# Attention inside a two-layer conditioned block on one core: one ring of three PSUM banks, an earlier accumulator copy, output weights prepared on GpSimd, values products ahead of the projection

**Profiler page.** How to read it: one execution, slowest core, us unless ns; L and a number is a source line. 1 busy time by engine, 2 the same in 40 slices (tenths; PEclk the granted TensorE clock), 3 DMA queues, 4 the chain that set the end, 5 groups by cost and what they waited for, 6 DMA issues and landing times. The chain is left out here.

```text
span 1195.9 us, 17664 instructions
## 1 busy us (share of the span) xinstructions
PE 1115.1 (93%) x6816; PEld 713.3 (60%) x6816; DVE 783.6 (66%) x1166; ACT 714.0 (60%) x864; POOL 588.2 (49%) x305
## 2 busy tenths in 40 slices
PE   6999999999999998999989999999999999889997
PEld 5655555555555553788776555555555555439985
DVE  4656665666666678865874556665656666787685
ACT  3166666666666677483245666666666666674543
POOL 2076667667666768000003666765666665621000
PEclk9999999999999999999999999999999999999998
DMA  6000000000000011201002000000000000110100
GB/s 155 18 1 10 10 10 10 1 10 9 10 1 10 9 29 52 79 1 44 1 1 80 9 2 9 10 10 1 19 3 8 10 1 1 36 71 10 36 1 36
DMA packets 27362, 24.61 MB, mean 21 GB/s; under 512 B 6416, under 2 KB 24720, under 8 KB 27280
## 3 DMA queue, kind: packets, MB, share of 16 engines
q1 hardware_dynamic: 27280, 23.49, 6.4%
HBM read 21.38 MB, written 2.10 MB: 20 GB/s over the span
## 5 line engine op out<-in xcount | busy, mean ns | idle before, releaser
L539 POOL TENSOR_TENSOR acc<-acc,pb 128x1024 f32<-128x1024 f32 x180 | 444.4, 2469 | 174.1 <-ACT pb L1119 159.8
L696 DVE TENSOR_REDUCE mpart<-ps 128x1 f32<-128x512 f32 x512 | 329.3, 685 | 249.1 <-PE ps L1297 246.2
L1119 ACT ACTIVATE pb<-ps 128x1024 f32<-128x1024 f32 x256 | 248.5, 1023 | 224.3 <-PE ps L1327 222.6
L1297 PE MATMUL ps<-pt 64*128 64x512 f32 x1536 | 247.5, 425 | 28.9 <-DVE mpart L696 19.9
L1347 PE MATMUL ps<-pb,vn 128*64 128x512 f32 x1024 | 247.5, 604 | 16.9 <-ACT o_raw L1092 16.9
L1297 PEld LDWEIGHTS ps<-pt 64*128 64x128 f32 x1536 | 132.1, 185 | 181.4 <-issue 156.8
L1078 ACT COPY ps<-mb 128x1024 f32<-128x1024 f32 x222 | 220.1, 1033 | 1.0
L1327 PE MATMUL ps<-pt 64*128 64x512 f32 x1536 | 199.6, 391 | 3.8 <-ACT ps L1078 3.6
L1327 PEld LDWEIGHTS ps<-pt 64*128 64x128 f32 x1536 | 143.6, 184 | 45.6 <-ACT ps L1078 10.6
L1347 PEld LDWEIGHTS ps<-pb,vn 128*64 128x64 f32 x1024 | 63.7, 136 | 130.1 <-issue 96.3
L539 POOL TENSOR_TENSOR acc<-pb 128x1024 f32<-128x1024 f32 x30 | 72.1, 2403 | 134.4 <-ACT pb L1119 134.4
(11 more groups left out here) (158 smaller groups left out, 1599.5 us busy)
## 6 DMA issues: line engine op xcount, KB each, us to landing
wraw<-in_L_cond_W_qkv_dram SPq DMA_DIRECT2D x32, 128.0 KB, 2.2
xs<-in_x_dram SPq DMA_DIRECT2D x4, 512.0 KB, 4.6
wvraw<-in_L_cond_W_qkv_dram SPq DMA_DIRECT2D x16, 128.0 KB, 2.2
Wof<-in_L_cond_W_out_dram SPq DMA_DIRECT2D x2, 1024.0 KB, 5.3
W1s<-in_L_cond_W_dram SPq DMA_DIRECT2D x2, 1024.0 KB, 4.9
W2s<-in_L_cond_W_dram SPq DMA_DIRECT2D x2, 1024.0 KB, 7.2
out_dram<-xs SPq DMA_DIRECT2D x4, 512.0 KB, 2.6
Wm<-in_L_cond_W_mod_dram SPq DMA_DIRECT2D x2, 512.0 KB, 5.9
```

The source lines that it names most:

```text
L539: g_.tensor_tensor(acc[:, c, :, :], other, pb[:, s % 4, :, :], ALU.add).then_inc(presum_done, 1)
L696: v.tensor_reduce(mpart[:, h * TPC + t, kc:kc + 1], ring[bank], AX.X, ALU.max).then_inc(ring_free[bank], 1)
L1119: a.activation(pb[:, s % 4, :, :], st[s % 2], ACT.Exp, scale=DH ** -0.5).then_inc(exp_done, 1)
L1297: i = mm(ring[banks[h]], q[par][hs, qs], k[par][hs, ks], start=(q is qh and k is kh), stop=q is ql)
```

**Old kernel.**

| | before |
|---|---|
| time, median of 3 runs | 1198.69 us (1195.8 to 1199.96) |
| profiled execution: time, span | 1197.77 us, 1195.9 us |
| PE busy, share of the span | 1115.1 us, 93% |
| DVE busy | 783.6 us, 66% |
| ACT busy | 714.0 us, 60% |
| POOL busy | 588.2 us, 49% |
| PE busy in 760 to 820 us, steady pairs | 58.02 us of 60 |
| PE busy in 1000 to 1060 us, last pair of the second row | 50.68 us of 60 |
| TensorE clock granted, mean | 0.991 |

**Task.**

```python
qkv = x @ W_qkv
q, k, v = jnp.split(qkv, 3, axis=-1)          # each reshaped to (B, T, 16 heads, 64)
attn = jnp.einsum('bqhd,bkhd->bhqk', q, k) * DH ** (-0.5)
attn = jax.nn.softmax(attn, axis=-1)
out = jnp.einsum('bhqk,bkhd->bqhd', attn, v).reshape(Bq, Tq, INNER)
return out @ W_out + b_out
...
x = x + g_msa * _attention(_modulate(_layernorm(x), sh_msa, sc_msa), W_qkv, W_out, b_out)
x = x + g_mlp * _ff(_modulate(_layernorm(x), sh_mlp, sc_mlp), W1, b1, W2, b2)
```

**Patch.** One ring of three banks (6, 7 and 5), in turn, now serves maxima, projections and row sums in the pairs; before, maxima had banks 6 and 7 and the others bank 5. In each double step TensorE does `pv` before the projection. ScalarE copies the accumulator ahead of the two exponentials and alternates exponentials and fills. The output weights get a place of their own, are loaded in pair 1, and are gated and split by GpSimd in halves in pairs 1 to 6. The rests OTl of pairs 0 to 6 move from VectorE to GpSimd, and the second `normalise` moves from double step 5 to 4. W1h, xTh and W2h change places; the copy to W2h waits for the output projection's last tile.

```diff
+RING_FIRST, RING_NEXT, RING_MAIN = (3, 4, 0, 1), (0, 1), (0, 1, 2)
+def ring_uses():
+    uses, full, free = {}, [0] * 5, [0] * 5
+    def take(key, banks, signals=True):
+        bank = banks[len(taken) % len(banks)]
+        taken.append(bank)
+        uses.setdefault(key, []).append((bank, full[bank], free[bank]))
+        full[bank] += signals
+        free[bank] += 1
...
+        for p in range(PAIRS):
+            taken = []
+            for d in range(STEP2):
+                for n in (2 * d, 2 * d + 1):
+                    if unit(p, n)[0] < PAIRS:
+                        take_item(b, p, unit(p, n)[1], RING_MAIN)
+                if product_beside(p, d):
+                    take_item(b, p, product_beside(p, d)[1], RING_MAIN)
+                if sums_beside(p, d):
+                    take((b, "sum", sums_beside(p, d)), RING_MAIN, False)
...
-        ring = [ps[:, n, :] for n in (6, 7, 0, 1)]
+        ring = [ps[:, n, :] for n in (6, 7, 5, 0, 1)]
...
 # GpSimd
+            def output_weights(b, n):
+                kind, half = divmod(n, 2)
+                js = slice(half * PAIRS // 2, (half + 1) * PAIRS // 2)
+                if kind == 0:
...
+                    g_.tensor_tensor(Wof[:, js, :], Wof[:, js, :], gates[:, b, 0:1, :].to_broadcast([P, PAIRS // 2, D]),
...
+                    g_.tensor_copy(Woh[:, js, :], Wof[:, js, :]).then_inc(woh_done, 1)
...
+                    g_.tensor_tensor(Wol[:, js, :], Wof[:, js, :], Woh[:, js, :].bitcast(F32),
...
+                        if s == 0 and p > 1:
+                            attention_rest(b, p - 2)
+                        if s == 10 and last:
+                            attention_rest(b, p - 1)
+                        if s == WO_STEP and 0 < p < 7:
+                            output_weights(b, p - 1)
...
 # VectorE
-                        if d == 5 and p > 0 and not last:
-                            normalise(b, p - 1, 1)
...
                         if d == 4 and p > 0 and not last:
                             over_sums(b, p - 1, 1, 1)
+                            normalise(b, p - 1, 1)
...
-                        if p > 0 and d == (5 if last else REST_STEP):
-                            attention_rest(b, p - 1, slice(0, T))
...
 # ScalarE
-                        for s in (2 * d, 2 * d + 1):
-                            exponential(b, p, s)
                         if d == 1 and p > 0:
                             take_output(b, p - 1, 1)
                         if d == 5:
                             take_output(b, p, 0)
                         S = g * STEPS + 2 * d + 2
+                        exponential(b, p, 2 * d)
+                        if d not in (3, 7):
+                            fill(S)
+                        exponential(b, p, 2 * d + 1)
...
                 act.wait_ge(w2f_done, b + 1)
+                act.wait_ge(y_full, b * 24 + 8)
                 a.copy(W2h[:, :, :], W2s[:, :, :]).then_inc(w2h_done, 1)
...
 # TensorE
-                        wanted = product_beside(p, d)
-                        if wanted:
-                            projection(b, wanted[0], wanted[1], slot(None, b, p, wanted[1]))
                         if d > 0:
                             pv(b, p, 2 * d - 2)
                             pv(b, p, 2 * d - 1)
...
+                        wanted = product_beside(p, d)
+                        if wanted:
+                            projection(b, wanted[0], wanted[1], RING[b, p, wanted[1]][0])
```

More of the change, by code:

```diff
@@ L49 @@
 STEP2 = STEPS // 2
[L51 to L55, removed]
 BIAS_STEP = 4
-GATE_STEP = 2
-WO_SPLIT = 3
-WOL_STEP = 4
+WO_STEP = 8
 STAT_STEPS = (1, 3)
 LEAD_STEP = 6
-REST_STEP = 7
 VECTOR_ADDS = 9
@@ L114, in sums_beside, with take_item @@
     return None
[L117 to L126, removed]
+RING_FIRST, RING_NEXT, RING_MAIN = (3, 4, 0, 1), (0, 1), (0, 1, 2)
[7 more added lines that the diff above has]
+        free[bank] += 1
+    def take_item(b, p, item, banks):
+        for _ in range(2 if item[0] == "max" else 1):
+            take((b, p, item), banks)
+    for b in range(B):
+        taken = []
+        for item in PROLOGUE:
+            take_item(b, None, item, RING_NEXT if b else RING_FIRST)
+        for p in range(PAIRS):
+            taken = []
+            for d in range(STEP2):
[6 more added lines that the diff above has]
+                    take((b, "sum", sums_beside(p, d)), RING_MAIN, False)
+        taken = []
+        take((b, "sum", (PAIRS - 1, 1)), (2,), False)
+        uses[b, "end"] = list(free)
+        if b == 0:
+            uses["first"] = [sum(1 for k, v in uses.items() if len(k) == 3 and k[1] is None for u in v if u[0] == n) for n in range(5)]
+    return uses
+RING = ring_uses()
 def wait_alone(eng, sem, value, tick):
@@ L141, in ln_seq @@
     return b * 4 + k + (1 if b < B - 1 else 0)
[L144 to L158, removed]
 def for_pairs(emit):
@@ L223, in dit_kernel @@
         wvh = sb("wvh", [P, KD, 2 * P], F32R)
+        W1h = at("W1h", [P, KD, MLP], F32R, place[0])
         vn1 = sb("vn1", [P, TT, 2 * P])
@@ L226, in dit_kernel @@
         vn = [sb("vn0", [P, TT, 2 * P]), vn1]
-        W2h = at("W2h", [P, MB, D], F32R, place[0])
+        xTh = at("xTh", [P, KD, T], F32R, place[0])
         acc = sb("acc", [P, NC, 2, CH])
@@ L266, in dit_kernel @@
         qrs = at("qrs", [P, TT, H1], F32, k1 + 8192 + 2048)
-        W1h = at("W1h", [P, KD, MLP], F32R, k1 + 16384)
-        Wqvkh = at("Wqvkh", [P, KD * 3 * D], F32R, k1 + 16384)
+        Woh = at("Woh", [P, PAIRS, D], F32R, k1 + 16384)
+        Wof = at("Wof", [P, PAIRS, D], F32, k1 + 24576)
+        Wol = at("Wol", [P, PAIRS, D], F32R, k1 + 24576)
+        W2h = at("W2h", [P, MB, D], F32R, k1 + 16384)
+        Wqvkh = at("Wqvkh", [P, KD * 3 * D], F32R, k1 + 24576)
         QT = at("QT", [P, KD, T], F32, k1 + 16384)
-        xTh = at("xTh", [P, KD, T], F32R, k1 + 24576)
         Y = at("Y", [P, TT, D], F32, k1 + 24576)
@@ L319, in dit_kernel @@
         wv_ld, wvh_done, wv_done = sem("wv_ld"), sem("wvh_done"), sem("wv_done")
-        ring_full = [sem("ring_full0"), sem("ring_full1"), sem("ring_full2"), sem("ring_full3")]
-        ring_free = [sem("ring_free0"), sem("ring_free1"), sem("ring_free2"), sem("ring_free3")]
-        bank5_full, bank5_free = sem("bank5_full"), sem("bank5_free")
+        ring_full = [sem("ring_full0"), sem("ring_full1"), sem("ring_full2"), sem("ring_full3"),
+                     sem("ring_full4")]
+        ring_free = [sem("ring_free0"), sem("ring_free1"), sem("ring_free2"), sem("ring_free3"),
+                     sem("ring_free4")]
         neg_full, sum_full, rec_done = sem("neg_full"), sem("sum_full"), sem("rec_done")
@@ L343, in dit_kernel @@
             sem("qt_full"), sem("qt_done"), sem("ctx_full"), sem("ctx_done"), sem("ya_full"), sem("ya_done"))
[L345 to L351, removed]
         x_v = x.rearrange("b (p t) d -> b p t d", p=P)
@@ L421, in pair @@
                             load_w(b + 1, 0)
-                    else:
+                    if p == 1:
+                        sp.wait_ge(mod_done, MOD_OPS)
                         sp.wait_ge(st_full, (b * PAIRS + p) * STEPS + 1 + ST_CREDIT)
@@ L499, in split_wv, with attention_rest @@
                                  ALU.subtract).then_inc(wv_done, 1)
+            def output_weights(b, n):
+                kind, half = divmod(n, 2)
+                js = slice(half * PAIRS // 2, (half + 1) * PAIRS // 2)
+                if kind == 0:
+                    pool.wait_ge(wo_ld, 16 * (b + 1))
+                    g_.tensor_tensor(Wof[:, js, :], Wof[:, js, :], gates[:, b, 0:1, :].to_broadcast([P, PAIRS // 2, D]),
+                                     ALU.mult).then_inc(wof_done, 1)
+                elif kind == 1:
+                    pool.wait_ge(wof_done, 2 * b + 2)
+                    g_.tensor_copy(Woh[:, js, :], Wof[:, js, :]).then_inc(woh_done, 1)
+                else:
+                    pool.wait_ge(woh_done, 2 * b + 2)
+                    g_.tensor_tensor(Wol[:, js, :], Wof[:, js, :], Woh[:, js, :].bitcast(F32),
+                                     ALU.subtract).then_inc(wol_done, 1)
+            def attention_rest(b, p):
+                pool.wait_ge(oh_done, b * (PAIRS + 1) + p + 1)
+                g_.tensor_tensor(OTl[:, p, :], OT[:, p, :], OTh[:, p, :].bitcast(F32), ALU.subtract).then_inc(ol_done, 1)
             pool.wait_ge(consts, 1)
@@ L648, in over_sums @@
                 g2 = (b * PAIRS + p) * 2 + c
-                before = b * BANK5_B + BANK5["sum", (p, c)]
+                bank, _, before = RING[b, "sum", (p, c)][0]
                 dve.wait_ge(norm_done, g2 + 1)
@@ L652, in over_sums @@
                     dve.wait_ge(sum_full, g2 + 1 + SUM_CREDIT)
-                    v.reciprocal(rec[:, :], small_ps).then_inc(bank5_free, 1)
-                    dve.wait_ge(bank5_free, before + 2)
+                    v.reciprocal(rec[:, :], ring[bank]).then_inc(ring_free[bank], 1)
```

(121 more changed lines are left out.)

28 lines of the change are left out of this document (5 added, 23 removed).

**Effect.** Change in run time: +0.47%.

| | before | after |
|---|---|---|
| time, median of 8 runs each | 1200.09 us | 1205.85 us |
| ratio to before, 95% interval | | 1.0047 [1.0029, 1.0065] |
| span of the profiled execution | 1195.9 us | 1202.7 us |
| PE busy | 1115.1 us | 1114.9 us |
| DVE, ACT, POOL busy | 783.6, 714.0, 588.2 us | 779.7, 735.5, 639.0 us |

The account below looks back on a forecast made before the run. The prediction took TensorE to bound the kernel in the attention stage, idling there only in short waits. Its terms summed to 26 us less and 15 us more, about 1187 us, with a range of 1174 to 1200 us.

Parts of the forecast that it names:

- this collision: On VectorE, a projection ending its step puts its copy and subtraction just before the next maxima: 5 us of loss allowed.
- the bank at the pair boundary: Pair's last values product and next pair's first maxima unit share a bank; TensorE waits 0.9 us at ten boundaries: 9 us loss.
- slower case: Projection's two evacuations stall next maxima 0.5 us in four steps of 14 pairs: 28 us, about 1210 us; slower had 0.13.
- the third bank: Second maxima unit begins before both banks of the first are reduced; with VectorE relieved, 7 us off the maxima wait.
- The early copy of the accumulator: ScalarE's o_raw copy goes ahead of two exponentials, removing nearly all of TensorE's 16.9 us wait: about 15 us gain.
- The last pair and W2h: Each batch's last pair: ScalarE loses the output-weights copy, perhaps 4 us gain; W2h waits for the whole output projection, 1 us loss.

**Why the prediction was wrong.**

The prediction was 1187 us (1174 to 1200), faster; the kernel took 1205.85 us.

**The main cause** of the loss is the new order, values products ahead of the projection. With only this order put back the changed kernel took 1157.99 us, 48 us less, and with the banks put back to their old use, too, the order made a difference of 41 us (1242.1 against 1201.2 us). In VectorE's program the subtraction of a projection stands ahead of the reductions of the next step's first maxima unit. A projection that ends its step brings its subtraction (0.69 us, behind a copy of 0.59 us on ScalarE) just when that unit ends, both reductions of the unit wait behind it, and the second maxima unit on TensorE waits for a bank that they free. The prediction named this collision and allowed 5 us for it. This term failed: the order cost 48 us.

The starts on TensorE show where a steady pair, 55.45 us with the new order and 52.47 us with the old, lost most of its 3 us. Behind a subtraction the second maxima unit starts 1.60 us after the scores and takes 0.96 us, where it had 1.37 and 0.84 us. This happens in three steps of a pair; in the fourth it waits for a division in either order, 0.3 us longer in the old one, so that 0.7 us is left. Another 0.8 us is the bank at the pair boundary, below. And the lateness passes on within the step, which the prediction did not consider: one of the two negated maxima of a pair took 2.60 us in place of 0.69 us, since it now starts 0.3 us after an addition on GpSimd and not before it, and TensorE waited 1.0 us for the next bank. VectorE, GpSimd and TensorE at that place in the changed kernel:

```profile
297.72 1.29 DVE L721 TENSOR_REDUCE mpart<-ps 128x1 f32<-128x512 f32 x2
...
299.32 2.60 DVE L731 TENSOR_SCALAR mlb<-mx 128x1024 f32<-128x1024 f32 x1
```

```profile
299.01 5.14 POOL L566 TENSOR_TENSOR acc<-acc,pb 128x1024 f32<-128x1024 f32 x2
```

```profile
303.27 0.97 PE L1295 MATMUL ps<-pt 64*128 64x512 f32 x6 [1.02 <-DVE mpart L721]
```

And VectorE and GpSimd at the same place with only the order put back:

```profile
232.96 0.70 DVE L731 TENSOR_SCALAR mlb<-mx 128x1024 f32<-128x1024 f32 x1
```

```profile
233.16 5.26 POOL L566 TENSOR_TENSOR acc<-acc,pb 128x1024 f32<-128x1024 f32 x2 [1.50 <-ACT pb L1122]
```

The Trainium skill says in "SBUF — State Buffer", section "Who interferes with whom", that VectorE and GpSimd share one pair of ports as an exclusive lock, and that a VectorE instruction that uses this pair, as a `tensor_scalar` can, and one of GpSimd exclude each other: whichever issues first holds the pair for its whole instruction. The trace agrees: with the old order put back and all else as changed, the negated maxima took 0.69 us in the median of 32, and 2.1 us in the changed kernel.

The prediction's slower case, a stall of 0.5 us in four steps of 14 pairs, 28 us in place of 5, gave 1210 us. It had the right collision, but neither its size nor what passes on, and it lacked most of the gain of the third bank. That 1210 us lies near the measured 1205.85 us is luck.

**The third bank** was credited with 7 us, out of 19.9 us of waits for maxima that the profile listed. It is worth 36 to 43 us: with two banks 1201.2 us, with three 1158.0 us, order and all else alike. This step failed because it was priced from the listed waits, and the profile lists only those that show as idle time. In the kernel before, the second maxima unit of nearly every double step started 1.63 us after the scores, 0.14 us behind the second reduction; with three banks it starts after 1.37 us and takes 0.84 us in place of 0.96 us. That is 0.38 us in seven or eight steps of each pair, about 40 us in 14 pairs, and none of it was in the list. So the change held a gain of about 40 us and a loss of more than 40 us, and the prediction saw a small part of either; the sign hung on smaller terms, of which the late load was the largest.

**The load of the output weights** had no term in the sum. It was put behind a load that waits for the projections of a later pair, GpSimd stood still for 14.5 us in pair 1 of the first row and 14.9 us in that of the second, and the exponentials and TensorE with it. With the load alone moved ahead the changed kernel took 1195.63 us, 10 us less.

**The bank at the pair boundary**, 0.9 us at ten places, was right: the wait was 0.72 us at ten places, 7.2 us in all, and letting the ring run on from pair to pair took the kernel to 1197.89 us, 8 us less. With the old order this wait is gone, so it is a part of the 48 us.

**The early copy of the accumulator** did take away its wait, 16.9 to 1.2 us, where 15 us had been counted. But little of that reached the end. With the banks and the order put back, where the early copy stays, a steady pair takes 55.33 us against 55.87 us before. Together with the copy, the division by the second half's row sums had been moved to the step before, on VectorE, ahead of that step's subtraction; in that kernel the second maxima unit of the step behind it starts 2.43 us after the scores, not 1.63 us:

```profile
316.11 1.46 DVE L697 TENSOR_TENSOR OT<-o_raw,rec 128x512 f32<-128x512 f32 x1
```

```profile
317.32 1.54 PE L1327 MATMUL ps<-pt 64*128 64x512 f32 x12
319.75 0.97 PE L1297 MATMUL ps<-pt 64*128 64x512 f32 x6 [0.89 <-DVE mpart L723]
```

So 0.86 us saved became 0.80 us of a new wait in every steady pair. Most of the half microsecond that the pair did gain is the subtraction for OTl, now on GpSimd: before, the second maxima unit of each pair's first step waited behind it and started 2.01 us after the scores, now 1.63 us. This is read from the starts; no run put the division or the OTl subtraction back alone.

**The last pair and W2h**: 4 us of gain and 1 us of loss had been allowed. TensorE's waits for o_raw there fell from 2.4 to 0.6 us, but the output projection then waited 3.2 us in the first row and 1.8 us in the second for VectorE's last subtraction, where it had waited 0.9 us before: in both kernels four additions of 5.2 us stand right ahead of that subtraction on VectorE. With the banks and the order put back, the stretch from the seventh pair's first row sums to those behind the output projection's first tile took 60.2 and 60.1 us in the two rows, where the kernel before took 59.8 and 61.8 us: 1.2 us less over both, of the 4 us allowed. The copy to W2h waited 1.0 us in all for its new condition; what that cost the kernel was not run.

**What to carry to other kernels.**

Before moving an operation later in one engine's program, follow its consumers into the programs of the other engines: what stands behind them in program order moves too, and may be what frees the next bank. Price a buffer from the starts of the instructions that use it, not only from the listed waits: here TensorE lost a quarter of a microsecond in nearly every step and was shown as 93% busy. When work goes to another engine, look at what its load queues behind.

**What the runs showed of the hardware.**

In the second row the stall behind the late load cost more than its idle time. Behind a wait of TensorE of 2.2 us for fills the granted clock was 0.50, the 1.2 GHz level, where it had been 1.00, and six score matmuls took 1.65 us in place of 0.96 us. Windows of the changed kernel (us, PE busy, PEld, DVE, ACT, POOL, granted clock, DMA share, GB/s):

```profile
744.00:748.00 4.00, 3.90 (x26) 2.24 (x22) 4.00 (x4) 0.00 (x0) 4.00 (x2) 1.00 0.00 0
748.00:752.00 4.00, 1.70 (x8) 0.83 (x6) 1.75 (x3) 3.71 (x4) 3.71 (x3) 0.75 0.00 0
752.00:756.00 4.00, 3.65 (x16) 2.62 (x17) 0.69 (x2) 3.70 (x5) 3.86 (x3) 0.50 0.00 0
756.00:760.00 4.00, 4.00 (x23) 2.40 (x22) 2.26 (x3) 2.03 (x2) 3.78 (x4) 0.90 0.00 0
```

In the first row the same stall, with waits of 2.0 and 1.1 us, left the clock at 1.00; but there the clock was 0.50 from 488 to 492 us, behind the wait of 3.2 us ahead of the output projection. What decides between the two was not tried.
